# Who builds the one-hot tiles of the edge windows, and when the degree sum is taken: a GNN and FFN kernel

## The chip, the cores and the metric

The kernel runs on one core of a Trainium2 chip. The metric is the device time of one execution in microseconds (us). Five engines work side by side: TensorE (PE, with its weight loads as PEld), VectorE (DVE), ScalarE (ACT), GpSimd (POOL) and SyncE (SP, which issues DMAs). Each runs its own instruction stream in order, and they wait for each other by semaphores. Matmul results go to PSUM, eight banks of 512 fp32 columns. A hardware throttle grants TensorE's clock at one of two levels, 2.4 or 1.2 GHz.

## The reference

`x` has 1250 rows of 1024. 40,000 edges (src, dst) are sorted by dst; the dst are drawn as 1250·u², so low node numbers have far more edges.

```
def _sage_layer(h, edge_src, edge_dst, deg_inv, W_self, W_neigh, b):
    msg = h[edge_src]
    agg = jax.ops.segment_sum(msg, edge_dst, num_segments=h.shape[0])
    mean = agg * deg_inv[:, None]
    return h @ W_self + mean @ W_neigh + b
...
h = jax.nn.relu(_sage_layer(x, ..., W_self0, W_neigh0, b0))
out = _sage_layer(h, ..., W_self1, W_neigh1, b1)
...
x = x + gnn(layernorm(x));  x = x + ffn(layernorm(x))
```

The FFN is square(relu(x @ W_fc.T)) @ W_proj.T, 4096 wide, and its result drives five steps of a spiking neuron per element, whose spikes are counted. All of it is fp32.

## The kernel before, in words

The gather and the segment sum are turned into a product with a matrix of edge counts, at[src, dst] (1280×1280), built once and used by both layers. The nodes are cut in ten tiles of 128. The edges stand in 320 chunks of 125, one edge per partition. The dst nodes are cut in 40 windows of 32 nodes, and for each window only the chunks that may hold its edges are visited. The counts of a window are a sum of small matmuls over chunks: a one-hot of src within its tile (`src_hot`, 125×128, bf16) against a one-hot of (tile of src, dst in window) (`key_hot`, 125×320). Three chunks make a set, and there are three set buffers: set 0 is the head of a window, sets 1 and 2 are taken in turn by a loop, six chunks a round, whose bounds are read from memory at run time. So a window has 1 + 2·(rounds) sets.

- POOL builds the head set's `src_hot` (`head_of_window`, L603 to L611): it copies the six column scalars to `current`, then makes three one-hots.
- DVE builds the head set's `key_hot` and both one-hots of every loop set (L893 to L909).
- PE multiplies a set when its one-hots are ready and gives the buffer back by `hot_used` (L1258 to L1279). ACT copies the finished window out of PSUM, and SP stores four windows as one tile of `at`.

The stages in order are: a start, in which window 0 is built; A0, ten units of 48 matmuls (layer-norm rows times W_neigh0), with windows 1 to 9 each before the sixth of eight k-steps of a unit; S0, the same with W_self0, with windows 10 to 39, four to a unit, 12 dense matmuls apart (`WINDOW_SLOTS`, L63); G0, ten units in which a tile of `at` multiplies the A0 results (`aggregate`, 40 matmuls each); then the second layer in A1, S1 and G1, and the FFN. PE takes the windows in program order, so a window that isn't ready holds up the dense matmuls behind it.

At the start POOL also makes the low parts of two of the eight k-slices of the weights (`POOL_LOW`, L618 to L621), while DVE makes the other six (`low_of_w`).

In G0, DVE sums each tile of `at` over the sources (`sum_at`, L1032), PE turns that into a column of degrees by a tiny matmul (`degree`, L1349), and DVE takes its inverse (`inverse_degree`). `take_aggregate` then scales the unit's result by it. The row so made is transposed by PE (`turn_row`) within the next unit, after 28 of the 40 matmuls, and split in high and low part by ACT (`high_of_row`) and DVE (`low_of_row`, L951).

Of the kernel before, what the change touches and what calls it, by code (L numbers as in the profile page):

```python
# [21 lines left out]
TILES = (NODES + T - 1) // T  # L22
# [50 lines left out]
def gnn_ffn(nc, x, dst_cols, src_cols, dst_rows, w_self0, w_neigh0, b0, w_self1, w_neigh1, b1,  # L73
            w_fc, w_proj, out):
    with ExitStack() as ctx:
        def sem(name):
            return ctx.enter_context(nc.semaphore(name))
# [27 lines left out]
        def put_from(address, *what):  # L105
# [25 lines left out]
        w = put("w", [128, KD, 2, D], F32R)  # L131
# [14 lines left out]
        counts_tile, edge_col, iota, zero_w, current, src_hot, key_hot = put_from(  # L146
            at_at, ("counts_tile", [128, TILES, T], F32),
            ("edge_col", [P, 2, CHUNKS + PAD_CHUNKS], F32), ("iota", [128, WINDOW_COLS], F16), ("zero_w", [P, T], F16),
            ("current", [P, 2, SET], F32), ("src_hot", [P, 3, SET, 128], BF16),
            ("key_hot", [P, 3, SET, WINDOW_COLS], BF16))  # L150


# [70 lines left out]
        many_steps = sem("many_steps")  # L223
        many_ready = sem("many_ready")
        table_loaded = sem("table_loaded")
        current_ready = sem("current_ready")
        current_seen = sem("current_seen")
        src_hot_ready = sem("src_hot_ready")
        key_hot_ready = [sem(f"key_hot_ready{s}") for s in range(3)]
        hot_used = [sem(f"hot_used{s}") for s in range(3)]  # L230
        counts_summed = sem("counts_summed")
# [117 lines left out]
        def range_registers(engine, name):  # L349
            return [engine.alloc_register(f"{name}_{end}{j}") for j in range(2) for end in ("first", "end")]  # L350
# [224 lines left out]
        def _(pool):  # L575
# [21 lines left out]
            nc.gpsimd.tensor_copy(ident_narrow[:, :], ident[:, :]).then_inc(constants, 1)  # L597


            first_registers = range_registers(pool, "pool_pair0")  # L600
            registers = range_registers(pool, "pool")

            def head_of_window(w, first, end):  # L603
                pool.wait_ge(hot_used[HEAD_SET], w + 1)
                nc.gpsimd.tensor_copy(current[:, :, :], edge_col[:, :, ds(first - SET, SET)]).then_inc(current_ready, 1)  # L605
                pool.wait_ge(current_ready, w + 1)
                pool.sem_inc(current_seen, 1)
                for c in range(SET):
                    ins = nc.gpsimd.tensor_scalar(src_hot[:, HEAD_SET, c, :], iota[0:P, 0:128], current[:, 0, c:c + 1],  # L609
                                                  None, ALU.is_equal)  # L610
                ins.then_inc(src_hot_ready, 1)  # L611

            pool.wait_ge(edge_cols_ready, 2)
            pool.wait_ge(range_ready, 1)
            pool.wait_ge(constants, 14)
            ranges = load_ranges(pool, first_registers, 0)
            head_of_window(0, *ranges[0])
            for k in POOL_LOW:  # L618
                pool.wait_ge(w_high, k + 1)
                nc.gpsimd.tensor_tensor(w[:, k, LO, :], raw_w(k), w[:, k, HI, :].bitcast(F32),  # L620
                                        ALU.subtract).then_inc(w_low_pool, 1)  # L621
            head_of_window(1, *ranges[1])
            with pool.Fori(1, WINDOWS // 2) as pair:
                ranges = load_ranges(pool, registers, 2 * pair)
                for i in range(2):
                    head_of_window(2 * pair + i, *ranges[i])


            pool.wait_ge(pair_done, 2 * (G1 + TILES))
# [201 lines left out]
        def _(dve):  # L831
# [51 lines left out]
            nc.vector.tensor_copy(window_range[:, :].rearrange("p (t e) -> p e t", e=2),  # L883
                                  range_f[:, :, :]).then_inc(range_ready, 1)
            dve.wait_ge(range_ready, 1)
            dve.wait_ge(edge_cols_ready, 2)
            dve.wait_ge(constants, 14)

            visit = dve.alloc_register("dve_visit")
            dve.reg_mov(visit, 1)  # L890
            registers = range_registers(dve, "dve")

            def window_of_edges(v, first, end):  # L893
                dve.wait_ge(current_ready, v + 1)
                for c in range(SET):
                    ins = nc.vector.tensor_scalar(key_hot[:, HEAD_SET, c, :], iota[0:P, :], float(v * WINDOW_COLS),
                                                  current[:, 1, c:c + 1], ALU.add, ALU.is_equal)
                ins.then_inc(key_hot_ready[HEAD_SET], 1)
                with dve.Fori(first, end, LOOP_CHUNKS) as g:
                    for i, s in enumerate(LOOP_SETS):  # L900
                        dve.wait_ge(hot_used[s], visit)
                        for c in range(SET):
                            chunk = g + (SET * i + c)
                            nc.vector.tensor_scalar(src_hot[:, s, c, :], iota[0:P, 0:128],  # L904
                                                    edge_col[:, 0, ds(chunk, 1)], None, ALU.is_equal)
                            ins = nc.vector.tensor_scalar(key_hot[:, s, c, :], iota[0:P, :], float(v * WINDOW_COLS),  # L906
                                                          edge_col[:, 1, ds(chunk, 1)], ALU.add, ALU.is_equal)
                        ins.then_inc(key_hot_ready[s], 1)
                    dve.reg_add(visit, visit, 1)  # L909

            ranges = [None]
# [115 lines left out]
            def sum_at(n):  # L1027

                dve.wait_ge(at_in[n % 2], 16 * (n // 2 + 1))
                if n >= 1:  # L1030
                    dve.wait_ge(deg_done, n)
                nc.vector.tensor_reduce(at_sum[:, :], at_raw[n % 2][:, :, :].rearrange("p a d -> p d a"), AX.X,  # L1032
                                        ALU.add).then_inc(at_sum_ready, 1)

            def inverse_degree(n):
                dve.wait_ge(deg_done, n + 1)
                nc.vector.tensor_scalar(dinv[:, n:n + 1], bank[:, 4, n:n + 1], 1.0, None, ALU.max).then_inc(deg_steps, 1)
                dve.wait_ge(deg_steps, 2 * n + 1)
                nc.vector.reciprocal(dinv[:, n:n + 1], dinv[:, n:n + 1]).then_inc(deg_steps, 1)
# [29 lines left out]
            for n in range(TILES):  # L1069
                if n >= 1:  # L1070
                    take_aggregate(0, n - 1)
                    sum_at(n)
                if n < 2:
                    low_of_w(2, n)
                if n >= 1:
                    low_of_row(1, n - 1)
                inverse_degree(n)
                if 2 <= n < KD:
                    low_of_w(2, n)
            take_aggregate(0, TILES - 1)  # L1080
# [161 lines left out]
        def _(pe):  # L1242
# [13 lines left out]
            ranges = [None]  # L1256

            def products_of_set(v, s, use, start=False):  # L1258
                if s == HEAD_SET:
                    pe.wait_ge(src_hot_ready, use)  # L1260
# [85 lines left out]
            def degree(n):  # L1346

                pe.wait_ge(at_sum_ready, n + 1)
                nc.tensor.matmul(bank[:, 4, n:n + 1], at_sum[:, :], ones_col[:, :], start=True, stop=True).then_inc(deg_done, 1)  # L1349

            def aggregate(l, n):

                u, j = (G0, G1)[l] + n, n % 2

                def products(left, s, exact):
                    for b in (HI, LO):
                        for q in range(2):
                            right = z[:, s, b, q * HALF:(q + 1) * HALF]
                            ins = nc.tensor.matmul(bank[:, 2 * (u % 2) + q, :], left[j][:, s, :],  # L1359
                                                   right.bitcast(F32) if exact else right,  # L1360
                                                   start=(s == 0 and b == HI), stop=(s == TILES - 1 and b == LO))
                    return ins

                pe.wait_ge(at_in[j], 16 * (l * TILES // 2 + n // 2 + 1))
                wait_taken(pe, u - 2)
                with pe.If(few_edges):
                    for s in range(TURN_AT):
                        products(at, s, exact=False)
                if l == 0:
                    degree(n)  # L1370
                if n >= 1:
                    turn_row(l + 1, n - 1)
                with pe.If(few_edges):
                    for s in range(TURN_AT, TILES):
                        ins = products(at, s, exact=False)
                    ins.then_inc(pair_done, 2)
                with pe.If(many_edges):
                    for s in range(TILES):
                        ins = products(at_raw, s, exact=True)
                    ins.then_inc(pair_done, 2)  # L1380

            for n in range(TILES):
                aggregate(0, n)
            dense(A1, 0, {1: lambda: turn_row(1, TILES - 1)})
            for p in range(1, TILES):
# [122 lines left out]
```

## Time and profile before

| | |
|---|---|
| three executions | 1688.68, 1689.42, 1694.26 us; median 1689.42 |
| profiled execution | 1694.26 us, its span 1692.5 us |
| PE busy | 1632.8 us, 96% of the span |
| DVE, ACT, POOL busy | 941.1, 382.7, 108.0 us |
| chain that ended last | PE 90%, DVE 4% |
| mean granted clock | 0.988 of 2.4 GHz |

Busy shares are averages over stages with different limits. The start ends at 48.5 us, A0 and the first unit of S0 at 225.9, the windows of S0 at about 346, S0 at 365 and G0 at about 465; these are the stretches to read.

### The profile page before, as it was taken

To read this page: it belongs to the slowest core of one execution; us is meant where nothing else is said; L and a number is where in the kernel's file an instruction comes from. 1 tells how busy PE (TensorE), PEld (TensorE's weight loads), DVE (VectorE), ACT (ScalarE), POOL (GpSimd) and SP (SyncE) were. 2 spreads that over 40 slices of the span, in tenths; PEclk is the share of its full clock that TensorE was granted. 3 is DMA by queue.
4 is the path that set the end of the run, shared out by engine and by line. 5 is a ranking of instruction groups with operands and counts; after the bars stand their busy time and mean duration, and the time that the engine had idled before them with its cause. 6 is when DMAs were issued, how large, how long until landed. Compare 5 with 4: busy or idle time off the path is not lost.

```text
span 1692.5 us, 22023 instructions
## 1 busy us (share of the span) xinstructions
PE 1632.8 (96%) x7761; PEld 1362.1 (80%) x7764; DVE 941.1 (56%) x1876; ACT 382.7 (23%) x594; POOL 108.0 (6%) x192
## 2 busy tenths in 40 slices
PE   4888999999999999999999999999999999999997
PEld 1666777788888888788898998989989888888884
DVE  8766599845511322356343433433434588888768
ACT  2111121101111200012221311312313222222348
POOL 3011134500000000001000000000001000000000
PEclk9999999999999999999999999999999999999998
DMA  3322143357552454447511211202204233322321
GB/s 148 140 110 87 38 159 134 132 187 262 209 193 100 163 184 173 155 164 231 211 64 36 99 50 50 99 25 74 91 33 149 100 112 112 111 109 104 113 96 47
DMA packets 55918, 205.36 MB, mean 121 GB/s; under 512 B 5330, under 2 KB 13852, under 8 KB 50340
## 3 DMA queue, kind: packets, MB, share of 16 engines
q1 hardware_dynamic: 53524, 191.76, 31.9%
q0 software_dynamic: 2320, 12.58, 1.9%
q8 instruction: 50, 0.82, 0.2%
q14 instruction: 24, 0.20, 0.0%
HBM read 153.85 MB, written 50.47 MB: 121 GB/s over the span
## 4 chain that ended last, share of the span: by engine, by line
PE 90%; DVE 4%; issue 2%; ACT 2%; DMA 1%; DVEq 0%; SPq 0%; ACTq 0%
PE bank L1316 26%; PE bank L1410 25%; PE bank L1429 24%; PE bank L1359 10%; PE bank L1263 3%; PE bank L1289 2%; DVE key_hot L906 1%; DVE src_hot L904 1%; ACT spikes L811 1%; DMA fc_raw<-w_fc 1%; ACT sign L824 0%; DMA pr_raw<-w_proj 0%; DVE lif_a L1218 0%; DVE stats L921 0%; DVE lif_c L1212 0%
## 5 line engine op out<-in xcount | busy, mean ns | idle before, releaser
L1316 PE MATMUL bank<-w,xt 128*128 128x512 f32 x1920 | 455.1, 396 | 1.4 <-DVE w L966 1.4
L1410 PE MATMUL bank<-x2t,fc_w 128*128 128x384 f32 (+1 forms) x2304 | 441.3, 352 | 3.9 <-ACT relu L776 3.9
L1410 PEld LDWEIGHTS bank<-x2t,fc_w 128*128 128x128 f32 x2304 | 414.2, 189 | 29.3 <-DVE fc_w L1103 3.7
L1316 PEld LDWEIGHTS bank<-w,xt 128*128 128x128 f32 x1920 | 361.2, 190 | 77.1 <-issue 1.7
L1429 PE MATMUL bank<-pr_w,hid 128*128 128x512 f32 (+1 forms) x1824 | 418.8, 390 | 0.0
L1429 PEld LDWEIGHTS bank<-pr_w,hid 128*128 128x128 f32 (+1 forms) x1824 | 338.2, 185 | 75.5
L1177 DVE TENSOR_TENSOR y<-y,bank 128x512 f32<-128x512 f32 (+1 forms) x152 | 104.2, 687 | 215.2 <-PE bank L1429 215.2
L1359 PE MATMUL bank<-z,at 128*128 128x512 f32 x800 | 189.0, 395 | 0.0
L1359 PEld LDWEIGHTS bank<-z,at 128*128 128x128 f32 x800 | 150.3, 190 | 30.8
L771 ACT ACTIVATE pr_w<-pr_raw 128x1024 fp32r<-128x1024 f32 x64 | 67.1, 1049 | 363.8 <-PE bank L1429 360.8
L1120 DVE TENSOR_TENSOR square<-relu 128x384 f32<-128x384 f32 (+1 forms) x96 | 56.9, 592 | 143.3 <-ACT relu L776 143.3
L1263 PE MATMUL bank<-key_hot,src_hot 125*128 125x320 bf16 x474 | 87.7, 325 | 27.0 <-DVE key_hot L906 22.9
L906 DVE TENSOR_SCALAR key_hot<-iota,edge_col 125x320 bf16<-125x320 f16 x354 | 110.1, 311 | 0.0
L904 DVE TENSOR_SCALAR src_hot<-iota,edge_col 125x128 bf16<-125x128 f16 x354 | 95.2, 269 | 16.3 <-PE bank L1263 15.8
L776 ACT ACTIVATE relu<-bank 128x384 f32<-128x384 f32 (+1 forms) x96 | 49.8, 519 | 226.6 <-PE bank L1410 226.6
L1263 PEld LDWEIGHTS bank<-key_hot,src_hot 125*128 125x128 bf16 x474 | 41.5, 102 | 70.2 <-DVE key_hot L906 42.6
L1103 DVE TENSOR_TENSOR fc_w<-fc_raw,fc_w 128x1024 fp32r<-128x1024 f32 x64 | 78.2, 1222 | 27.0 <-ACT fc_w L766 15.1
L960 DVE TENSOR_TENSOR z<-bank,z 128x1024 fp32r<-128x1024 f32 x20 | 24.5, 1224 | 116.2 <-ACT z L678 116.2
L1114 DVE TENSOR_TENSOR pr_w<-pr_raw,pr_w 128x1024 fp32r<-128x1024 f32 x64 | 78.0, 1219 | 1.6 <-ACT pr_w L771 1.6
L609 POOL TENSOR_SCALAR src_hot<-iota,current 125x128 bf16<-125x128 f16 x120 | 76.9, 653 | 8.2 <-POOL current L605 8.2
L1020 DVE TENSOR_TENSOR rows<-bank,bias 128x1024 f32<-128x1024 f32 x20 | 24.4, 1219 | 87.4 <-PE bank L1316 87.4
L766 ACT ACTIVATE fc_w<-fc_raw 128x1024 fp32r<-128x1024 f32 x63 | 65.9, 1046 | 10.0 <-DMA fc_raw<-w_fc 10.0
(125 smaller groups left out, 842.8 us busy)
## 6 DMA issues: line engine op xcount, KB each, us to landing
fc_raw<-w_fc SPq DMA_DIRECT2D x64, 512.0 KB, 4.4
pr_raw<-w_proj SPq DMA_DIRECT2D x64, 512.0 KB, 3.5
xt<-xt_dram SPq DMA_DIRECT2D x24, 1024.0 KB, 5.0
xt_dram<-xt SPq DMA_DIRECT2D x18, 1024.0 KB, 4.3
at<-at_dram SPq DMA_DIRECT2D x20, 640.0 KB, 5.4
part_dram<-rows SPq DMA_DIRECT2D x20, 512.0 KB, 3.8
rows<-part_dram SPq DMA_DIRECT2D x20, 512.0 KB, 4.5
rows<-x SPq DMA_DIRECT2D x18, 512.0 KB, 5.0
```

What stands on the lines that cost most here:

```text
L609: ins = nc.gpsimd.tensor_scalar(src_hot[:, HEAD_SET, c, :], iota[0:P, 0:128], current[:, 0, c:c + 1], None, ALU.is_equal)
L771: nc.scalar.activation(pr_of(j)[:, HI, :], pr_raw[:, j % 2, :], ACT.Copy).then_inc(pr_high, 1)
L904: nc.vector.tensor_scalar(src_hot[:, s, c, :], iota[0:P, 0:128], edge_col[:, 0, ds(chunk, 1)], None, ALU.is_equal)
L906: ins = nc.vector.tensor_scalar(key_hot[:, s, c, :], iota[0:P, :], float(v * WINDOW_COLS), edge_col[:, 1, ds(chunk, 1)], ALU.add, ALU.is_e ...
L1103: nc.vector.tensor_tensor(fc_w[:, q, :, LO, :], fc_raw[:, q, :, :], fc_w[:, q, :, HI, :].bitcast(F32), ALU.subtract).then_inc(fc_low, 1)
L1114: nc.vector.tensor_tensor(pr_of(j)[:, LO, :], pr_raw[:, j % 2, :], pr_of(j)[:, HI, :].bitcast(F32), ALU.subtract).then_inc(pr_low, 1)
L1177: nc.vector.tensor_tensor(part, part, bank[0:height, 2 * (n % 2) + q, :], ALU.add).then_inc(y_added, 1)
L1263: ins = nc.tensor.matmul(bank[:, 4 + v % 2, 0:WINDOW_COLS], src_hot[:, s, c, :], key_hot[:, s, c, :], start=(start and c == 0), stop=False)
L1316: ins = nc.tensor.matmul(bank[:, 2 * (u % 2) + q, :], xt[j][:, a, k, :], w[:, k, b, q * HALF:(q + 1) * HALF], start=(k == 0 and m == 0), s ...
L1359: ins = nc.tensor.matmul(bank[:, 2 * (u % 2) + q, :], left[j][:, s, :], right.bitcast(F32) if exact else right, start=(s == 0 and b == HI) ...
L1410: ins = nc.tensor.matmul(bank[:, 4 + (c if g == 0 else j % 2), 0:n], fc_w[:, j % 2, k, a, :], x2t[g][:, k, v, c0:c0 + n], start=(k == 0 an ...
L1429: ins = nc.tensor.matmul(bank[0:height, 2 * (n % 2) + q, :], hid_of(g, j)[:, a, n * T:n * T + height], pr_of(j)[:, v, q * HALF:(q + 1) * H ...
```

## The change

The change has two parts. In the windows, POOL now makes `src_hot` for every set and not only for the head; per set it copies the scalars to a `current` buffer of that set and then makes the three one-hots. DVE makes only `key_hot`, and takes its scalars from `current`. In G0, PE's `degree(n)` stands ahead of `aggregate(0, n)` and no longer between its 28th and 29th matmul, DVE's `inverse_degree(n)` moves up in its round, and `sum_at(n + 1)` is made a round ahead, after `low_of_row(1, n - 1)`.

```diff
-            ("current", [P, 2, SET], F32), ("src_hot", [P, 3, SET, 128], BF16),
+            ("current", [P, 3, 2, SET], F32), ("src_hot", [P, 3, SET, 128], BF16),
...
-            def head_of_window(w, first, end):
+            def src_one_hots(s, chunk, use):
+                nc.gpsimd.tensor_copy(current[:, s, :, :], edge_col[:, :, ds(chunk, SET)]).then_inc(current_ready[s], 1)
+                pool.wait_ge(current_ready[s], use)
+                pool.sem_inc(current_seen[s], 1)
+                for c in range(SET):
+                    ins = nc.gpsimd.tensor_scalar(src_hot[:, s, c, :], iota[0:P, 0:128], current[:, s, 0, c:c + 1], None,
+                                                  ALU.is_equal)
+                ins.then_inc(src_hot_ready[s], 1)
+
+            def window_of_edges(w, first, end):
                 pool.wait_ge(hot_used[HEAD_SET], w + 1)
...
+                src_one_hots(HEAD_SET, first - SET, w + 1)
+                with pool.Fori(first, end, LOOP_CHUNKS) as g:
+                    for i, s in enumerate(LOOP_SETS):
+                        pool.wait_ge(hot_used[s], visit)
+                        src_one_hots(s, g + SET * i, visit)
+                    pool.reg_add(visit, visit, 1)
...
-            head_of_window(0, *ranges[0])
+            window_of_edges(0, *ranges[0])
             for k in POOL_LOW:
...
+            def key_one_hots(v, s, use):
+                dve.wait_ge(current_ready[s], use)
+                for c in range(SET):
+                    ins = nc.vector.tensor_scalar(key_hot[:, s, c, :], iota[0:P, :], float(v * WINDOW_COLS),
+                                                  current[:, s, 1, c:c + 1], ALU.add, ALU.is_equal)
+                ins.then_inc(key_hot_ready[s], 1)
+
...
-                        dve.wait_ge(hot_used[s], visit)
-                        for c in range(SET):
-                            chunk = g + (SET * i + c)
-                            nc.vector.tensor_scalar(src_hot[:, s, c, :], iota[0:P, 0:128],
-                                                    edge_col[:, 0, ds(chunk, 1)], None, ALU.is_equal)
...
                 if n >= 1:
                     take_aggregate(0, n - 1)
-                    sum_at(n)
+                inverse_degree(n)
                 if n < 2:
                     low_of_w(2, n)
                 if n >= 1:
                     low_of_row(1, n - 1)
-                inverse_degree(n)
+                if n + 1 < TILES:
+                    sum_at(n + 1)
                 if 2 <= n < KD:
                     low_of_w(2, n)
...
-                if l == 0:
-                    degree(n)
...
             for n in range(TILES):
+                degree(n)
                 aggregate(0, n)
```

The first place is POOL's program from window 0 to the weights' low parts. Here is the kernel before:

```order
L605 COPY current<-edge_col 125x6
L609 TENSOR_SCALAR src_hot<-iota,current 125x128 x3
L620 TENSOR_TENSOR w<-w_landing,w 128x1024 x2
L605 ISA
L605 COPY current<-edge_col 125x6
L609 TENSOR_SCALAR src_hot<-iota,current 125x128 x3
```

And the changed kernel at the same place:

```order
L606 COPY current<-edge_col 125x6
L610 TENSOR_SCALAR src_hot<-iota,current 125x128 x3
L617 UNCONDITIONAL_BRANCH
L606 ISA
L606 COPY current<-edge_col 125x6
L610 TENSOR_SCALAR src_hot<-iota,current 125x128 x3
L606 ISA
L606 COPY current<-edge_col 125x6
L610 TENSOR_SCALAR src_hot<-iota,current 125x128 x3
L621 ISA
L617 COMPARE_AND_BRANCH
L630 TENSOR_TENSOR w<-w_landing,w 128x1024 x2
```

The loop of window 0 with its two sets a round now stands between the head and the two low parts of the weights (L630), and each window carries such a loop.

The second place is DVE's program in G0, in the rounds of n = 1 and n = 2 (rows_71 and rows_72 are the targets of `take_aggregate`, xt_67 and xt_68 those of `low_of_row`). Before:

```order
L1049 SCALAR_TENSOR_TENSOR rows_71<-bank,dinv,rows_69 128x1024
L1032 TENSOR_REDUCE at_sum<-at_75 128x128
L966 TENSOR_TENSOR w<-w_raw,w 128x1024
L951 SCALAR_TENSOR_TENSOR xt_67<-bank,xt_67 128x512 x2
L1037 TENSOR_SCALAR dinv<-bank 128x1
L1039 RECIPROCAL dinv<-dinv 128x1
L1049 SCALAR_TENSOR_TENSOR rows_72<-bank,dinv,rows_70 128x1024
L1032 TENSOR_REDUCE at_sum<-at_74 128x128
```

And in the changed kernel:

```order
L1054 SCALAR_TENSOR_TENSOR rows_71<-bank,dinv,rows_69 128x1024
L1042 TENSOR_SCALAR dinv<-bank 128x1
L1044 RECIPROCAL dinv<-dinv 128x1
L971 TENSOR_TENSOR w<-w_raw,w 128x1024
L956 SCALAR_TENSOR_TENSOR xt_67<-bank,xt_67 128x512 x2
L1037 TENSOR_REDUCE at_sum<-at_74 128x128
L1054 SCALAR_TENSOR_TENSOR rows_72<-bank,dinv,rows_70 128x1024
```

The reduction that follows `take_aggregate` before (for the unit PE is in) now follows `low_of_row` (for the unit after it).

The third place is PE's program at units 1 and 2 of G0. Before:

```order
L1359 MATMUL bank<-z,at_75 128x512 x28
L1366 UNCONDITIONAL_BRANCH
L1349 MATMUL bank<-ones_col,at_sum 128x1
L1289 MATMUL bank<-ident,rows_71 128x128 x8
L1373 COMPARE_AND_BRANCH
L1359 MATMUL bank<-z,at_75 128x512 x12
```

And in the changed kernel:

```order
L1354 MATMUL bank<-ones_col,at_sum 128x1
L1371 COMPARE_AND_BRANCH
L1364 MATMUL bank<-z,at_75 128x512 x28
L1371 UNCONDITIONAL_BRANCH
L1294 MATMUL bank<-ident,rows_71 128x128 x8
L1376 COMPARE_AND_BRANCH
L1364 MATMUL bank<-z,at_75 128x512 x12
```

The degree matmul (L1349, now L1354) moved from behind the 28 matmuls to the head of the unit.

## Rows read from the trace of the kernel before

**Rows 1.** The page: busy time (share of span) and instructions; one costly group.
```profile
PE 1632.8 (96%) x7761; PEld 1362.1 (80%) x7764; DVE 941.1 (56%) x1876; ACT 382.7 (23%) x594; POOL 108.0 (6%) x192
...
L1263 PE MATMUL bank<-key_hot,src_hot 125*128 125x320 bf16 x474 | 87.7, 325 | 27.0 <-DVE key_hot L906 22.9
```

**Rows 2.** Busy time by stretch (length, engines, clock, DMA): the windows of S0.
```profile
225.90:346.00 120.10, 120.10 (x650) 90.29 (x650) 107.75 (x443) 12.69 (x29) 59.29 (x116) 1.00 0.41 143
```

**Rows 3.** Instructions that write src_hot: duration ns min/median/max, first and last start.
```profile
L609 POOL TENSOR_SCALAR src_hot<-iota,current x120: 591/604/808, 11.1 to 343.0; 125x128 bf16<-125x128 f16 x120
```

**Rows 4.** Busy time by stretch of DVE's src_hot instructions alone (x counts them).
```profile
0.00:46.00 46.00, 15.77 (x54) 1.00 0.36 136
46.00:88.00 42.00, 6.00 (x24) 0.92 0.41 150
88.00:108.00 20.00, 4.46 (x18) 0.91 0.21 80
108.00:204.00 96.00, 18.19 (x72) 0.98 0.19 73
```

**Rows 5.** Timeline of the start: start us, us, engine, line, xcount, [idle before, releaser].
```profile
20.02 3.14 PE L1263 MATMUL bank<-key_hot,src_hot 125*128 125x320 bf16 x9 [3.01 <-DVE key_hot L896]
...
25.17 2.45 DVE L906 TENSOR_SCALAR key_hot<-iota,edge_col 125x320 bf16<-125x320 f16 x1
25.18 4.64 POOL L620 TENSOR_TENSOR w<-w_landing,w 128x1024 fp32r<-128x1024 f32 x2 [12.30 <-ACT w L685]
...
45.97 1.28 DVE L954 TENSOR_TENSOR xt<-bank,xt 128x512 fp32r<-128x512 f32 x2
...
48.53 0.77 PE L1316 MATMUL bank<-w,xt 128*128 128x512 f32 x1 [1.43 <-DVE w L966]
```

**Rows 6.** Timeline of A0: window 1, and dense matmuls after windows 2 and 3.
```profile
71.00 1.40 PE L1263 MATMUL bank<-key_hot,src_hot 125*128 125x320 bf16 x9
72.15 2.20 POOL L609 TENSOR_SCALAR src_hot<-iota,current 125x128 bf16<-125x128 f16 x3 [0.21 <-POOL current L605]
73.49 0.58 PE L1263 MATMUL bank<-key_hot,src_hot 125*128 125x320 bf16 x3 [1.09 <-DVE key_hot L906]
74.65 0.58 PE L1263 MATMUL bank<-key_hot,src_hot 125*128 125x320 bf16 x3 [0.58 <-DVE key_hot L906]
...
99.47 7.13 PE L1316 MATMUL bank<-w,xt 128*128 128x512 f32 x24
...
116.89 5.74 PE L1316 MATMUL bank<-w,xt 128*128 128x512 f32 x24
```

**Rows 7.** Busy time by stretch, within window 1; the third number from the end is the granted clock.
```profile
75.20:78.60 3.40, 2.41 (x9) 0.84 (x9) 3.33 (x19) 0.00 (x0) 0.00 (x0) 0.50 0.00 0
```

**Rows 8.** Timeline of S0: windows 10 and 39 on PE, and a head set.
```profile
225.90 1.40 PE L1263 MATMUL bank<-key_hot,src_hot 125*128 125x320 bf16 x9
...
234.84 0.19 POOL L605 COPY current<-edge_col 125x6 f32 x1 [1.94 <-PE bank L1263]
235.06 0.87 DVE L896 TENSOR_SCALAR key_hot<-iota,current 125x320 bf16<-125x320 f16 x3 [0.57 <-POOL current L605]
235.23 1.76 POOL L609 TENSOR_SCALAR src_hot<-iota,current 125x128 bf16<-125x128 f16 x3 [0.20 <-POOL current L605]
...
344.61 1.40 PE L1263 MATMUL bank<-key_hot,src_hot 125*128 125x320 bf16 x9
```

**Rows 9.** Timeline of G0: its entry, and unit 1 from the transposes on.
```profile
363.76 2.47 DVE L1032 TENSOR_REDUCE at_sum<-at 128x128 f32<-128x1280 f32 x1 [8.20 <-DMA at<-at_dram]
365.02 6.52 PE L1359 MATMUL bank<-z,at 128*128 128x512 f32 x28
...
380.86 1.07 PE L1289 MATMUL bank<-ident,rows 128*128 128x128 f32 x8
381.69 9.35 PE L1359 MATMUL bank<-z,at 128*128 128x512 f32 x40
382.22 1.29 DVE L951 SCALAR_TENSOR_TENSOR xt<-bank,xt 128x512 fp32r<-128x512 f32 x2 [2.85 <-ACT xt L670]
```

More of the change, by code:

```diff
@@ L225, in gnn_ffn @@
         table_loaded = sem("table_loaded")
-        current_ready = sem("current_ready")
-        current_seen = sem("current_seen")
-        src_hot_ready = sem("src_hot_ready")
+        current_ready = [sem(f"current_ready{s}") for s in range(3)]
+        current_seen = [sem(f"current_seen{s}") for s in range(3)]
+        src_hot_ready = [sem(f"src_hot_ready{s}") for s in range(3)]
         key_hot_ready = [sem(f"key_hot_ready{s}") for s in range(3)]
@@ L597, in _ @@
             nc.gpsimd.tensor_copy(ident_narrow[:, :], ident[:, :]).then_inc(constants, 1)
+            visit = pool.alloc_register("pool_visit")
+            pool.reg_mov(visit, 1)
             first_registers = range_registers(pool, "pool_pair0")
             registers = range_registers(pool, "pool")
-            def head_of_window(w, first, end):
-                pool.wait_ge(hot_used[HEAD_SET], w + 1)
-                nc.gpsimd.tensor_copy(current[:, :, :], edge_col[:, :, ds(first - SET, SET)]).then_inc(current_ready, 1)
-                pool.wait_ge(current_ready, w + 1)
-                pool.sem_inc(current_seen, 1)
-                for c in range(SET):
-                    ins = nc.gpsimd.tensor_scalar(src_hot[:, HEAD_SET, c, :], iota[0:P, 0:128], current[:, 0, c:c + 1],
-                                                  None, ALU.is_equal)
-                ins.then_inc(src_hot_ready, 1)
+            def src_one_hots(s, chunk, use):
[7 more added lines that the diff above has]
+            def window_of_edges(w, first, end):
+                pool.wait_ge(hot_used[HEAD_SET], w + 1)
+                src_one_hots(HEAD_SET, first - SET, w + 1)
[4 more added lines that the diff above has]
+                    pool.reg_add(visit, visit, 1)
             pool.wait_ge(edge_cols_ready, 2)
@@ L621, in _ @@
                                         ALU.subtract).then_inc(w_low_pool, 1)
-            head_of_window(1, *ranges[1])
+            window_of_edges(1, *ranges[1])
             with pool.Fori(1, WINDOWS // 2) as pair:
@@ L625, in _ @@
                 for i in range(2):
-                    head_of_window(2 * pair + i, *ranges[i])
+                    window_of_edges(2 * pair + i, *ranges[i])
             pool.wait_ge(pair_done, 2 * (G1 + TILES))
@@ L885, in _ @@
             dve.wait_ge(range_ready, 1)
-            dve.wait_ge(edge_cols_ready, 2)
             dve.wait_ge(constants, 14)
@@ L891, in _ @@
             registers = range_registers(dve, "dve")
-            def window_of_edges(v, first, end):
[L894 to L898, printed above, removed]
-                with dve.Fori(first, end, LOOP_CHUNKS) as g:
-                    for i, s in enumerate(LOOP_SETS):
-                        dve.wait_ge(hot_used[s], visit)
-                        for c in range(SET):
-                            chunk = g + (SET * i + c)
-                            nc.vector.tensor_scalar(src_hot[:, s, c, :], iota[0:P, 0:128],
-                                                    edge_col[:, 0, ds(chunk, 1)], None, ALU.is_equal)
-                            ins = nc.vector.tensor_scalar(key_hot[:, s, c, :], iota[0:P, :], float(v * WINDOW_COLS),
-                                                          edge_col[:, 1, ds(chunk, 1)], ALU.add, ALU.is_equal)
-                        ins.then_inc(key_hot_ready[s], 1)
+            def key_one_hots(v, s, use):
[4 more added lines that the diff above has]
+                ins.then_inc(key_hot_ready[s], 1)
+            def window_of_edges(v, first, end):
+                key_one_hots(v, HEAD_SET, v + 1)
+                with dve.Fori(first, end, LOOP_CHUNKS) as g:
+                    for s in LOOP_SETS:
+                        key_one_hots(v, s, visit)
                     dve.reg_add(visit, visit, 1)
@@ L1258, in products_of_set @@
             def products_of_set(v, s, use, start=False):
-                if s == HEAD_SET:
-                    pe.wait_ge(src_hot_ready, use)
+                pe.wait_ge(src_hot_ready[s], use)
                 pe.wait_ge(key_hot_ready[s], use)
```

## The prediction, made before the changed kernel was run

> **What bounds the kernel now.** I read the page's first section, then the busy time by stage, then the timelines of the start, of one window in A0, of the windows in S0 and of a unit in G0. The page shows PE busy for 1632.8 of 1692.5 us [rows 1], so what keeps PE from its next matmul lengthens the run, and what frees another engine does so only where PE waits for that engine. In the windows of S0 PE is busy for all of the 120.1 us, DVE for 107.8, POOL for 59.3 [rows 2]: DVE is close behind PE, and POOL has about half its time left. On average DVE's relief looks free; whether it is, POOL's time per set decides.
>
> How many sets there are: L1263 has 474 matmuls [rows 1], 158 sets of three. DVE's one-hots of src count the loop sets: 54 in window 0, then 24, 18 and 72 [rows 4]. Six go to a round, so window 0 has 9 rounds (19 sets), window 1 has 4 (9 sets), window 2 has 3 (7 sets), windows 3 to 8 have 2 each (5 sets). The remaining 158 - 19 - 9 - 7 - 30 = 93 sets are 31 windows of three, 9 to 39.
>
> **POOL's price of a set.** In S0 the copy starts at 234.84, the first one-hot at 235.23, and three take 1.76 us: 0.39 + 1.76 = 2.15. DVE's three key one-hots run beside them, 0.2 us behind the copy [rows 8], as they will in each set after. That is why I take this row. Its lower bound is the same: no one-hot took less than 591 ns, while the longest took 808 [rows 3]. The upper one is the row with DVE's two kinds of one-hot beside it, 2.20 for three [rows 6], so 2.6 a set. Overheads of loop and range load aren't seen for POOL: below by 0, above by the 1.94 us that POOL idles before the copy at 234.84 [rows 8], into which a range load of a pair fits. I take 0.55 a window.
>
> Removed from DVE are 354 one-hots. They are worth nothing where POOL is later than DVE was.
>
> **The start.** PE's first set is at 20.02 [rows 5]. POOL has head, set 1 and set 2 ready by then, for it starts as early as before. 16 sets are late: from the release of set 1, about 21.9, 16 x 2.15 and 8 loop turns of 0.16 end at 57.6. DVE's last key ends a little earlier, about 56.6. Before, DVE's loop ended at 45.97 [rows 5], with a stall in it: one key one-hot took 2.45 us where POOL's first product of w started, 4.64 us for the two [rows 5]. That stall goes, but those two now start at 57.6, where DVE goes from its low part of a row (1.28 us [rows 5]) to w's low parts. If the first holds DVE's w part, that starts at 59.9 and PE's dense matmuls at 61.2, against 48.53 [rows 5]: 12.7 us. Without it 10.7; held by both, 15. I take 12.7. The Trainium skill (SBUF — State Buffer, on its two separate sides) says that DVE with two SBUF inputs and GpSimd take one shared port pair by an exclusive lock for a whole instruction; by it the term is 12.7 or 15. The trace has the one stall above for it, with a one-input operation. The two slices that POOL makes are wanted only at the end of the unit and are hidden.
>
> **A0, windows 1 to 8.** The first three sets lie ready in both kernels. Window 1 starts at 71.00; one-hots of its fourth set begin at 72.15 and PE has that set at 73.49, the next at 74.65, 1.16 apart [rows 6]. With POOL the fourth is ready at about 72.2 + 2.15 = 74.35, 0.86 later, and each after it loses another 2.15 - 1.16 = 1.0. Window 1 (six late sets) loses 5.9, window 2 (four) 3.9, windows 3 to 8 (two each) 1.86 each, 11.2: together 21.0. Window 9 has three sets, all ready.
>
> The clock adds to it. In window 1 the granted clock was 0.50, the lower level, from 75.2 to 78.6, after sets with waits between [rows 7], and the 24 dense matmuls behind window 2 took 7.13 where those behind window 3 took 5.74 [rows 6]. Before, three of eight windows were so hit. The waits get longer in all eight: five more times about 1.6 is 8 us. Bounds 0 and 15.
>
> **S0, windows 10 to 39.** Window 10 starts at 225.90 and window 39 at 344.61 [rows 8]: 118.7 / 29 = 4.09 us a window, all of it PE's. POOL needs 3 x 2.15 + 0.55 = 7.0. It can be ahead by one window, no more, since there are three buffers. Then it works without a break and PE waits for it: 29 x (7.0 - 4.09) = 84.4 us. The lower bound with no overhead is 29 x 2.36 = 68; the upper, with 2.6 a set, 29 x (8.35 - 4.09) = 124. PE's waits of nearly 3 us can bring the lower clock here too. That costs nothing as long as PE has the 7 us: even at half speed all the way its part is 2 x 4.09 = 8.2, at most 1.2 a window more, 35 in all. As PE would then be busy all the time, and the clock rises when it is, I put down nothing.
>
> **G0.** Degree(0) now stands before the first product and waits for `sum_at(0)`. That starts when the DMA has landed, 363.76, and takes 2.47, to 366.2; PE's products started at 365.02 [rows 9]: 1.3 us with a hand-over of 0.1. Degree(1) is free, for `sum_at(1)` stands in a round without a row to split. From degree(2) on `sum_at(n + 1)` is queued behind `low_of_row(n - 1)`, and that row is turned only inside unit n. In the rows: transposes at 380.86, `low_of_row` 382.22 + 1.29 = 383.5, then 2.47 makes 386.0, seen by PE at 386.1. PE's remaining 12 of the 40 matmuls from 381.69 (9.35 us) end at 384.5 [rows 9]. So PE waits 1.6 us at the head of units 2 to 9, 8 x 1.6 = 12.8. G0 costs 14.1. `take_aggregate` follows a low part of w and the late sum, some 3 us later than before, but its row is wanted by PE only 28 matmuls into the unit, so nothing comes on top. Bounds: 0, if the sum is somehow early, and 18. Nothing is gained, as the degree matmul itself is the same.
>
> **Sum.** 12.7 + 21.0 + 8 + 84.4 + 14.1 = 140.2. On the profiled execution (1694.26, span 1692.5) that gives 1834.5. The median is 4.84 lower: 1830. From G0's end on nothing differs.
>
> **Rivals.**
>
> *POOL slower than the S0 row.* If POOL's one-hots meet DVE's as at 72.15 [rows 6], a set costs 2.6: S0 grows by 39, the 22 late sets of A0 and the 16 of the start by 0.45 each, 17. 1886; halfway 1858. For it: the mean of POOL's one-hots was above their minimum, and DVE's `take_self` can shift the keys once a unit. Against it: DVE makes only half as much, and right behind the copy. Chance 0.2, with a slow POOL loop (1 us more a window is 29 us) in it.
>
> *The clock rules S0.* PE stays at the lower level between waits, so a window costs up to 8.2: 1830 + up to 35 = 1865. Against it is that full work raises it. Chance 0.12.
>
> *G0 is hidden.* Should the sum be done in time, 14 us go: 1816. Against it stand the rows of unit 1. Chance 0.06.
>
> *POOL keeps up with PE.* The point is 4.09 / 3 = 1.36 us a set. Below it S0 costs nothing and PE no longer waits for DVE at the start; with sets at 1.0 to 1.1 window 0 loses its 4.6 us stall and some 2 us more, A0 2 us. If also G0 is at its bound of 0, this gives 1681. No row is near: three one-hots alone need 3 x 0.59 [rows 3]. The Trainium skill (GPSIMD Engine Reference, Engine selection) calls one-input work on GpSimd roughly line-rate. By that, 128 elements would be about as quick as on DVE, which is this rival; the trace disagrees, with 591 ns at least against the 0.27 us that DVE's instructions average in the first stretch of [rows 4] (15.77 us for 54, stall included). Chance 0.02.
>
> **How the numbers follow.** The forecast has 0.6, with a range of its own of 1805 to 1855. The rivals above it go to 1886, the one below to 1816. Leaving out 0.1 on each side gives 1800 to 1878. A difference of 0.3% (5 us) is what a measurement can tell. Faster 0.02 from the last rival, the same 0.01 from cases between it and the others, slower 0.97.
>
> **What would show it.** POOL busy without gaps through the windows of S0, copies about 2.15 to 2.3 apart, a window each 7.0, and PE's waits there ending on POOL's `src_hot`. The first dense matmul at about 61. In A0, L1263 waits of about 1.6 for each late set. In G0, the degree matmul starting right after `sum_at` ends, and eight waits of 1.6 on DVE. A window period of 4.1 to 5 would prove the forecast wrong, as would dense matmuls at half clock through S0, or a degree matmul without a wait.

## The result and the profile after

The changed kernel takes 1815.5 us (median of four), against 1691.5 for the kernel before in the same series: a ratio of 1.073, with a 95% interval of 1.069 to 1.077. Forecast were 1830 and a range of 1800 to 1878. The profiled execution has a span of 1817.1 us, 124.6 more than before. This execution took 1819.3 us, 3.8 above its median, and the profiled one of the kernel before 2.8 above its.

The page of the changed kernel; the busy times, two rows of the 40 slices, the chain, and the groups that answer to those in [rows 1]:

```profile
PE 1669.6 (92%) x7761; PEld 1373.8 (76%) x7764; DVE 896.1 (49%) x1522; ACT 383.4 (21%) x594; POOL 342.4 (19%) x664
...
POOL 7755558999000000000010000000000000000000
PEclk9978899999999999999999999999999999999998
...
PE 77%; POOL 9%; issue 6%; DVE 4%; ACT 2%; DMA 2%; POOLq 1%; SPq 0%; ACTq 0%; DVEq 0%
...
L610 POOL TENSOR_SCALAR src_hot<-iota,current 125x128 bf16<-125x128 f16 x474 | 291.4, 628 | 32.2 <-POOL current L606 32.2
...
L1268 PE MATMUL bank<-key_hot,src_hot 125*128 125x320 bf16 x474 | 100.7, 337 | 103.8 <-POOL src_hot L610 100.6
```

DVE has 45 us less to do and that bought nothing. POOL has 234 us more, at 0.9 and over in slices 8 to 10, and is now 9% of the chain that ended last. PE's idle time before L1268 rose from 27.0 to 103.8 us, and POOL's `src_hot` releases nearly all of it, where DVE's `key_hot` did before [rows 1].

The same execution by stretch (length, busy time of PE, PEld, DVE, ACT, POOL, then the granted clock, DMA share, GB/s): A0 with the first unit of S0, the windows of S0, the rest of S0, G0, and all behind it.

```profile
59.30:272.60 213.30, 178.22 (x756) 134.83 (x756) 106.34 (x282) 34.76 (x63) 116.39 (x209) 0.85 0.22 81
272.60:457.00 184.40, 137.24 (x648) 91.46 (x648) 84.68 (x269) 12.72 (x29) 165.51 (x348) 0.95 0.26 94
457.00:477.40 20.40, 19.43 (x87) 15.74 (x85) 3.67 (x3) 2.56 (x3) 0.00 (x0) 1.00 0.48 175
477.40:590.00 112.60, 103.04 (x489) 83.70 (x490) 55.71 (x65) 15.47 (x24) 0.00 (x0) 1.00 0.55 202
590.00:1817.00 1227.00, 1209.50 (x5714) 1040.29 (x5715) 610.77 (x799) 306.88 (x460) 14.31 (x11) 0.99 0.31 112
```

In the windows of S0 PE was busy throughout before [rows 2]; now it is for 137 of 184 us while POOL is for 166. By starts on PE's timeline the difference is made up so:

| stretch | before | after | longer by | forecast |
|---|---|---|---|---|
| first dense matmul | 48.53 | 59.37 | 10.8 | 12.7 |
| to window 10 | 177.4 | 213.3 | 35.9 | 29.0 |
| windows of S0, dense work behind 10 to dense work behind 39 | 118.7 | 183.2 | 64.5 | 84.4 |
| from there to A1's first matmul | 119.9 | 133.6 | 13.8 | 14.1 |

The sum is 125.0; behind it nothing differs by more than 0.4.

The timeline of the changed kernel in S0, on PE and POOL, is that of one window:

```profile
275.55 0.19 POOL L606 COPY current<-edge_col 125x6 f32 x1
275.94 1.76 POOL L610 TENSOR_SCALAR src_hot<-iota,current 125x128 bf16<-125x128 f16 x3 [0.20 <-POOL current L606]
277.65 0.19 POOL L606 COPY current<-edge_col 125x6 f32 x1
...
283.14 0.58 PE L1268 MATMUL bank<-key_hot,src_hot 125*128 125x320 bf16 x3
284.07 0.58 PE L1268 MATMUL bank<-key_hot,src_hot 125*128 125x320 bf16 x3 [0.35 <-POOL src_hot L610]
286.18 0.58 PE L1268 MATMUL bank<-key_hot,src_hot 125*128 125x320 bf16 x3 [1.52 <-POOL src_hot L610]
...
286.62 2.97 PE L1321 MATMUL bank<-w,xt 128*128 128x512 f32 x12
```

POOL's copies are 2.10 us apart, without a gap, over loop turns and window ends alike. PE finds the first set ready, waits 0.35 for the second and 1.52 for the third. One window takes 6.31 us, three times 2.10.

### The profile page after: what moved, and what is told of

It reads as the page before. It is cut to its first block, busy times and chain, and to the rows that moved or that the text cites. A ratio compares the mean times of both kernels' runs of the same rounds, so it can differ in the third digit from the quotient of the medians.

```text
span 1817.1 us, 21946 instructions
## 1 busy us (share of the span) xinstructions
PE 1669.6 (92%) x7761; PEld 1373.8 (76%) x7764; DVE 896.1 (49%) x1522; ACT 383.4 (21%) x594; POOL 342.4 (19%) x664
## 4 chain that ended last, share of the span: by engine, by line
PE 77%; POOL 9%; issue 6%; DVE 4%; ACT 2%; DMA 2%; POOLq 1%; SPq 0%; ACTq 0%; DVEq 0%
PE bank L1414 23%; PE bank L1433 22%; PE bank L1321 21%; PE bank L1364 8%; POOL src_hot L610 8%; PE bank L1294 1%; PE bank L1268 1%; DVE at_sum L1037 1%; ACT spikes L821 1%; POOL current L606 1%; DMA fc_raw<-w_fc 1%; DVE xt L956 1%; ACT sign L834 0%; DMA at<-at_dram 0%; ACT xt L680 0%
## 5 line engine op out<-in xcount | busy, mean ns | idle before, releaser
L1321 PE MATMUL bank<-w,xt 128*128 128x512 f32 x1920 | 475.5, 408 | 2.5 <-DVE w L971 2.5
L1321 PEld LDWEIGHTS bank<-w,xt 128*128 128x128 f32 x1920 | 376.3, 198 | 84.5 <-issue 2.8
L610 POOL TENSOR_SCALAR src_hot<-iota,current 125x128 bf16<-125x128 f16 x474 | 291.4, 628 | 32.2 <-POOL current L606 32.2
L905 DVE TENSOR_SCALAR key_hot<-iota,current 125x320 bf16<-125x320 f16 x474 | 130.8, 334 | 160.3 <-POOL current L606 159.5
L1268 PE MATMUL bank<-key_hot,src_hot 125*128 125x320 bf16 x474 | 100.7, 337 | 103.8 <-POOL src_hot L610 100.6
L1268 PEld LDWEIGHTS bank<-key_hot,src_hot 125*128 125x128 bf16 x474 | 38.2, 103 | 161.1 <-POOL src_hot L610 136.0
L640 POOL MEMSET y<- 128x6144 f32 x1 | 5.2, 5242 | 458.9 <-PE bank L1364 458.9
```

Source lines behind the costliest of these rows:

```text
L610: ins = nc.gpsimd.tensor_scalar(src_hot[:, s, c, :], iota[0:P, 0:128], current[:, s, 0, c:c + 1], None, ALU.is_equal)
L1321: ins = nc.tensor.matmul(bank[:, 2 * (u % 2) + q, :], xt[j][:, a, k, :], w[:, k, b, q * HALF:(q + 1) * HALF], start=(k == 0 and m == 0), s ...
```

## The experiments

### Each part alone

`windows_only` has the change in the windows and G0 as before. `degree_only` has the other part:

```diff
             for n in range(TILES):
+                degree(n)
                 aggregate(0, n)
...
-                    sum_at(n)
+                inverse_degree(n)
...
-                inverse_degree(n)
+                if n + 1 < TILES:
+                    sum_at(n + 1)
```

> The change's window part alone; G0 as before. Theory (the terms of start, A0 and S0 add up and are independent of G0): the changed kernel's profile puts the first product of G0 112.7 us later than before (477.68 against 365.02), 1.3 us of that by the degree's wait, so about 1691 + 111 = 1802, and G0 itself as long as before (100.7 us from first product to the first of A1). Rival (the two parts overlap, a later window part would hide the degree's wait): the window part alone costs all 124 us, about 1815.

Measured: 1800.6 us against 1689.8, a ratio of 1.066 (95% interval 1.064 to 1.068), 110.8 us more. The theory stands; the rival's 124 does not.

> The change's G0 part alone; windows as before. Theory (PE waits for the late sum, 1.2 us of idle plus hand-over at the entry and at the head of eight units): the time grows by about 13.8 us, to 1705, with eight waits of PE on at_sum. Rival (the wait comes only because the window part has shifted DMAs or DVE): no change, within 3 us of before.

Measured: 1705.4, 1.0089 (1.0072 to 1.0105), 15.6 us more, where 13.8 (1705) were expected; the interval covers both. So the wait needs only the G0 part, with the windows as they were, and the two parts add up: 110.8 + 15.6 = 126.4 against the 124.0 of both. PE's timeline of `degree_only` in G0:

```profile
373.20 0.38 PE L1350 MATMUL bank<-ones_col,at_sum 128*128 128x1 f32 x2 [1.04 <-DVE at_sum L1032]
...
382.62 0.28 PE L1350 MATMUL bank<-ones_col,at_sum 128*128 128x1 f32 x2
...
394.22 0.38 PE L1350 MATMUL bank<-ones_col,at_sum 128*128 128x1 f32 x2 [1.19 <-DVE at_sum L1032]
```

A wait of 1.04 at the entry, none in unit 1, 1.19 in unit 2 (and so in 3 to 9): where the prediction had them. A unit takes 11.67 us here against 10.15 before, so it loses 1.5, more than the 1.2 that the matmul idles. The weight load ahead of that matmul waits too (in the changed kernel up to 1.6 us for `at_sum`), which is the likely rest.

### The sum ahead of the row

```diff
                 if n < 2:
                     low_of_w(2, n)
+                if n + 1 < TILES:
+                    sum_at(n + 1)
                 if n >= 1:
                     low_of_row(1, n - 1)
-                if n + 1 < TILES:
-                    sum_at(n + 1)
```

> The changed kernel, but DVE makes the next tile's degree sum ahead of the low part of the row and not behind it. Theory (the sum is late because it is queued behind low_of_row, which waits for the turn inside the same unit): the eight waits go and one of about 1.3 at the entry stays; 12 us less than the changed kernel, about 1803. Rival (the sum is late because of the DMA that brings the tile, or because the degree stands ahead of the products at all): the waits stay near 1.2 us each and the time near 1815.

Measured: 1805.9 us (1.0689, 1.067 to 1.071), 9.6 less than the changed kernel, 12 expected. The two times are from different series; the traces say the same, for from the last window's dense work to A1 it takes 124.2 us where the changed kernel takes 133.6. Its timeline in G0, DVE and PE:

```profile
495.97 2.46 DVE L1037 TENSOR_REDUCE at_sum<-at 128x128 f32<-128x1280 f32 x1 [3.34 <-DMA at<-at_dram]
498.83 1.29 DVE L956 SCALAR_TENSOR_TENSOR xt<-bank,xt 128x512 fp32r<-128x512 f32 x2 [0.40 <-ACT xt L680]
...
501.13 0.28 PE L1354 MATMUL bank<-ones_col,at_sum 128*128 128x1 f32 x2
...
530.20 2.48 DVE L1037 TENSOR_REDUCE at_sum<-at 128x128 f32<-128x1280 f32 x1 [4.70 <-DMA at<-at_dram]
...
532.73 0.38 PE L1354 MATMUL bank<-ones_col,at_sum 128*128 128x1 f32 x2 [0.47 <-DVE at_sum L1037]
```

The degree matmul of 501.13 has no wait. Three later ones wait again, 0.47, 0.18 and 0.32: DVE now idles until the tile's DMA has landed (4.70 us before the sum of 530.20), and the sum ends just as PE wants it. So the queue order on DVE was the cause of the eight waits, and the DMA is next behind it; that is the part of the rival that holds. The wait at the entry stays, 1.01 us.

### One one-hot less in each set

`two_ops` is `windows_only` with one one-hot less in each set on POOL. PE multiplies the third chunk with the second's one-hot, so the counts, and with them the result, are not the right ones; only the time is of use.

```diff
-                for c in range(SET):
+                for c in range(2):
                     ins = nc.gpsimd.tensor_scalar(src_hot[:, s, c, :], ...
...
-                    ... src_hot[:, s, c, :], key_hot[:, s, c, :],
+                    ... src_hot[:, s, min(c, 1), :], key_hot[:, s, c, :],
```

> The window part alone, but POOL makes only two of the three one-hots of a set, and the third chunk is multiplied with the second's one-hot of src, so the counts are not the edges'. Theory (POOL's number of operations sets the pace, 0.39 for copy and hand-over plus 0.57 for each one-hot): a set takes 1.53 us instead of 2.10, a window of S0 4.6 us instead of 6.31, so S0's windows cost 15 us over before and not 64.5; about 1735 to 1740 in all. Rival (PE's or DVE's answer to POOL, the hand-over between three engines, is in the loop too): a window stays above 5 us.

Measured: 1719.9 us in a single run, 30 more than before. A window of S0 takes 4.58 us, three times 1.53, and the windows of S0 14.4 more than before. That is the theory: POOL alone sets the pace. As an operation and its 128 elements go together here, the run doesn't tell which of the two POOL's time follows. Its total of 1735 to 1740 was too high: the start and A0 shrank as well, so window 10 starts at 238.50, 12.6 later than before [rows 8] and not the 46.8 of the changed kernel.

### Half the one-hots on POOL

```diff
-                    for i, s in enumerate(LOOP_SETS):
-                        pool.wait_ge(hot_used[s], visit)
-                        src_one_hots(s, g + SET * i, visit)
+                    pool.wait_ge(hot_used[1], visit)
+                    src_one_hots(1, g, visit)
```

DVE makes both one-hots of set 2 as before; G0 is as before.

> The kernel before, but POOL makes the src one-hots of the head and of loop set 1, DVE those of loop set 2 and all keys; G0 as before. Theory (POOL pays 2.10 us a set and is late only where it exceeds the other engines): a window of S0 takes 2 x 2.10 = 4.21 instead of 4.09 us, 3.5 us in all; at the start a round of two sets takes 2.1 to 2.2 instead of 2.41 and the 4.6 us stall of DVE goes, while the low parts of w collide with DVE's (2.3): about 5 less; A0 within 2 of before. About 1689, same as before. Rival (DVE's and POOL's one-hots slow each other, 2.6 us a set): a window takes 4.9 or more and the kernel is 15 to 30 us slower than before.

Measured: 1715.3 us, 1.0146 (1.0127 to 1.0165), 25.5 slower than before. The size is the rival's, but its mechanism isn't there: a window takes 4.47 us and not 4.9. The timeline of POOL and PE at the start, and POOL's in S0:

```profile
25.29 0.19 POOL L606 COPY current<-edge_col 125x6 f32 x1 [1.20 <-PE bank L1275]
25.68 1.76 POOL L610 TENSOR_SCALAR src_hot<-iota,current 125x128 bf16<-125x128 f16 x3 [0.20 <-POOL current L606]
27.50 1.78 PE L1275 MATMUL bank<-key_hot,src_hot 125*128 125x320 bf16 x6 [1.57 <-POOL src_hot L610]
28.64 0.19 POOL L606 COPY current<-edge_col 125x6 f32 x1 [1.20 <-PE bank L1275]
...
52.33 0.98 PE L1275 MATMUL bank<-key_hot,src_hot 125*128 125x320 bf16 x3 [3.73 <-DVE key_hot L918]
...
260.75 0.26 POOL L606 COPY current<-edge_col 125x6 f32 x1 [0.26 <-PE bank L1275]
...
262.93 0.19 POOL L606 COPY current<-edge_col 125x6 f32 x1
...
265.05 0.19 POOL L606 COPY current<-edge_col 125x6 f32 x1
...
267.26 0.18 POOL L606 COPY current<-edge_col 125x6 f32 x1
...
269.74 0.19 POOL L606 COPY current<-edge_col 125x6 f32 x1 [0.33 <-PE bank L1275]
```

At the start three one-hots take 1.76 still, so nothing slows them, but a round takes 3.35 and not 2.1. POOL has one loop buffer here. It idles 1.20 until PE has used the set, while PE waits 1.57 for POOL's next; with two buffers of its own, as in the changed kernel, it doesn't wait between sets. At the end of window 0 the low parts of w hold DVE's last one-hots, and PE waits 3.73. The first dense matmul is at 54.75 (6.2 late), A0 takes 5.5 more, and a window of S0 4.47 (10.9 in all). In S0 the buffer explains only a part: head and loop set take turns there, POOL waits about 0.3 once in two windows, and its copies are else 2.1 to 2.2 apart. That two sets of POOL need more than a window's 4.09 us is the rest. All this is read from the waits; no kernel with a third buffer was run.

### The two low parts of w later

```diff
             for k in POOL_LOW:
+                pool.wait_ge(w_low, KD - len(POOL_LOW))
                 pool.wait_ge(w_high, k + 1)
```

> The kernel before, with one wait more: POOL makes its two low parts of w only when DVE has made its six. Theory (before, POOL's first of them holds DVE within window 0 for 4.6 us in all, on the path of PE): window 0 ends and the dense matmuls start 4.5 us earlier, at 44.0, and the two low parts are ready at about 54, ahead of the sixth k-step: 1685. Rival (they then come too late for the unit, or hold DVE elsewhere): PE waits for w_low_pool in unit 0 and the gain is under 2 us.

Measured: 1684.8 us, 0.9969 (0.9958 to 0.9979): 5 us faster than before, the first version that beats both kernels. Its timeline:

```profile
43.76 2.90 PE L1317 MATMUL bank<-w,xt 128*128 128x512 f32 x6 [1.44 <-DVE w L967]
...
49.37 4.75 POOL L621 TENSOR_TENSOR w<-w_landing,w 128x1024 fp32r<-128x1024 f32 x2 [36.70 <-DVE w L967]
...
50.78 0.99 DVE L982 TENSOR_TENSOR many<-many 1x1 f32<-1x1 f32 x1
```

The dense matmuls start at 43.76, 4.8 us earlier than in [rows 5], and PE has no wait for the two slices. The collision has moved: it now hits a DVE operation on one element, which takes 0.99 where it took 0.15, and nobody waits for it.

> Both edits of the two kernels before it in this list, half and late_low. Theory: the collision of the low parts of w at the end of window 0 goes as well, 2.3 us: about 1687; the start of the dense matmuls at 41 to 42 us. Rival (POOL's one-hots with DVE's beside them at 2.6 us a set): as in half, 15 to 30 us slower than before.

This kernel has the edits of `half` and `late_low`. Measured: 1712.6, 1.0126 (1.0108 to 1.0145). The dense matmuls start at 50.51, 4.2 earlier than in `half`, and a window of S0 still takes 4.46. The expected 1687 failed with the expectation on `half`; the 22.8 us over before lie in the rival's 15 to 30, but with the causes found in `half` and not with sets of 2.6 us.

### PE kept busy in its waits

```diff
+                if s != HEAD_SET:
+                    for _ in range(4):
+                        nc.tensor.matmul(bank[:, 4 + v % 2, 0:WINDOW_COLS], zero_w[:, :], iota[0:P, :], start=False,
+                                         stop=False)
                 pe.wait_ge(src_hot_ready[s], use)
```

> The changed kernel with four matmuls of zeros (320 columns, they add nothing) ahead of each loop set, in the time in which PE would wait for POOL. Theory (in A0 the lower clock comes from PE's waits between late sets, and costs 13.9 us more than before): the granted clock stays at 2.4 GHz in A0, the 24 dense matmuls behind a window take 5.7 instead of 7.8 to 8.2 us, and the whole is 14 to 17 us shorter than the changed kernel, about 1800; the sets come no earlier, 2.10 us apart, and S0 stays at 6.31 a window. Rival (the clock follows something else, or the added work delays the sets): the dense matmuls stay at 7.9 or the windows grow, and the time is 1815 or above.

Measured: 1803.8 us (1.067, 1.065 to 1.069), 11.7 under the changed kernel (10.0 if each is taken against the kernel before in its own series), for 14 to 17 expected. From the first dense matmul to window 10 the mean granted clock is 0.97 where the changed kernel has 0.85. First the changed kernel behind windows 1 and 3, then `filler` behind window 1:

```profile
95.66 8.24 PE L1321 MATMUL bank<-w,xt 128*128 128x512 f32 x24
...
140.89 7.84 PE L1321 MATMUL bank<-w,xt 128*128 128x512 f32 x24
```

```profile
87.52 0.58 PE L1272 MATMUL bank<-key_hot,src_hot 125*128 125x320 bf16 x3 [0.97 <-POOL src_hot L610]
...
89.61 0.58 PE L1272 MATMUL bank<-key_hot,src_hot 125*128 125x320 bf16 x3 [0.97 <-POOL src_hot L610]
...
96.35 5.72 PE L1325 MATMUL bank<-w,xt 128*128 128x512 f32 x24
```

The late sets are still 2.1 apart, and seven of the eight dense stretches behind windows 1 to 8 are back at 5.7; the one behind window 5 took 7.22. So the clock's share of A0 is caused by the waits, and matmuls that add nothing remove nearly all of it. The first dense matmul is 0.9 later, which takes a part of the gain. The expected gain was also sized on the changed kernel's profiled execution, in which the clock cost more than in others (see A0 below).

The last kernel puts three such matmuls behind loop set 1 in windows 1 to 8, on top of `late_low`:

```diff
                 ins.then_inc(hot_used[s], 1)
+                if s == 1 and 1 <= v < TILES - 1:
+                    for _ in range(3):
+                        nc.tensor.matmul(bank[:, 4 + v % 2, 0:WINDOW_COLS], zero_w[:, :], iota[0:P, :], start=False,
+                                         stop=False)
```

> The kernel before with late_low's wait, and three matmuls of zeros (320 columns, they add nothing) behind each product of loop set 1 in windows 1 to 8. Theory (the lower clock in A0 comes from PE's waits between late sets, also in the kernel before, where it made three stretches of 24 dense matmuls take 6.60, 7.13 and 7.35 us): these stretches take 5.7 and the time is 3 to 4 us under late_low's 1684.8, about 1681. Rival (the filling is too little, or delays the release of the buffers): the clock still falls, or windows 1 to 8 take longer than 9.16, 6.53 and 4.09 us, and the time is 1684.8 or above.

Measured: 1684.7 us, 0.9957 (0.9944 to 0.9971), faster than both kernels, but not separable from `late_low`; 1681 was expected. In its profile all dense stretches of A0 take 5.71 to 5.75 and the last dense stretch of S0 starts at 336.1 against 339.0 in `late_low`, the 3 us expected. Later the granted clock drops once more than there, between 800 and 820 us (0.83 in that stretch), in the FFN. The gain up to S0 is measured in one profile of each; whether it lasts to the end stays open.

## Why the prediction was right, and where its terms were off

**The bound.** Right. POOL is the bound in the windows of S0, busy for 165.5 of its 184.4 us, its sets one behind the other, and PE's waits end on POOL's `src_hot`.

**The start, 10.8 for 12.7.** The mechanism is in the trace: the loop ends, and DVE's first two low parts of w collide with POOL's two. The changed kernel at this place:

```profile
54.07 1.76 POOL L610 TENSOR_SCALAR src_hot<-iota,current 125x128 bf16<-125x128 f16 x3 [0.20 <-POOL current L606]
55.80 5.65 POOL L630 TENSOR_TENSOR w<-w_landing,w 128x1024 fp32r<-128x1024 f32 x2
...
55.88 6.65 DVE L971 TENSOR_TENSOR w<-w_raw,w 128x1024 fp32r<-128x1024 f32 x2
...
59.37 2.90 PE L1321 MATMUL bank<-w,xt 128*128 128x512 f32 x6 [2.50 <-DVE w L971]
```

The same two of DVE in the kernel before:

```profile
47.17 2.35 DVE L966 TENSOR_TENSOR w<-w_raw,w 128x1024 fp32r<-128x1024 f32 x2
```

Two low parts take DVE 6.65 us, where two took 2.35 before and POOL's two 4.64 [rows 5]. That is what alternating operations of the two engines add up to, 2.3 of POOL, 1.2 of DVE. PE starts behind the first of DVE's, one POOL operation later than without. By the exclusive lock of the Trainium skill's page SBUF — State Buffer (its two separate sides) the term had two values, and the trace agrees with the smaller. What was 1.8 too high is the end of the loop, 55.80 and not 57.6: a loop turn costs POOL nothing (I had 0.16 each), and a set takes 2.10 and not 2.15.

**A0, 35.9 for 29.0.** The late sets came nearly as worked out: window 3 takes 6.31 us to its dense matmuls where it took 4.09, and over windows 1 to 8 it is 5.6 + 4.0 + 6 x 2.2 = 22.9, for 21.0. The term that is off is the clock's, 13.9 for 8. I had five more drops at 1.6 (the drop in [rows 6] is 1.4). All eight windows are hit, as forecast, but harder: the 24 dense matmuls behind each take 7.8 to 8.2 us, 2.1 to 2.5 over the 5.7 of full speed, where the three drops before cost 0.9 to 1.6. The last part, -0.9, is unit 0, which is shorter.

This size belongs to one execution. `windows_only` has the same windows, and its profiled execution took A0 so (first dense matmul, the dense work behind window 3, window 10):

```profile
59.23 2.90 PE L1320 MATMUL bank<-w,xt 128*128 128x512 f32 x6 [2.50 <-DVE w L971]
...
138.19 5.74 PE L1320 MATMUL bank<-w,xt 128*128 128x512 f32 x24
...
266.15 1.40 PE L1267 MATMUL bank<-key_hot,src_hot 125*128 125x320 bf16 x9
```

That is 206.9 us, 29.5 more than before, and in `sum_before_row` it is 207.3. In both the stretch behind window 3 escaped the drop, the others were hit less, 6.8 to 7.9 us, and the clock's part is about 8, as forecast. So the clock costs A0 between about 8 and 14 us, depending on the execution.

**S0, 64.5 for 84.4.** This is the term that was mis-sized most, and it lies below the bound of 68 that I called lowest. Two sizes in it failed. I took 0.55 us a window for loop and range load, out of an idle time of 1.94 before a copy; it is 0, no gap is seen at either (16 us). And the set is 2.10: from one copy to the next, not from a copy to the end of the last one-hot (4 us), since instructions overlap by 0.05. The bound was wrong because I took a duration for a distance. That PE's lower clock costs nothing here was right: 0.95 granted over the stretch, period unchanged.

**G0, 13.8 for 14.1.** Right in place, count and size: entry and eight units. Unit 1 is free.

**The total.** Start, S0 and G0 were together 22.1 us too high and A0, in this execution, 6.9 too low. That the forecast is only 15 off is in part luck: errors of opposite sign.

**Rivals.** POOL at 2.6 us a set and the ruling clock did not come; nor did a hidden G0. POOL keeping up would have needed 1.36 us a set. `two_ops` at 1.53 misses it and still loses 14 us in S0, which fits that point: 3 x 1.53 is 0.5 over 4.09, 29 times. On the Trainium skill's sentence that one-input work is roughly line-rate on GpSimd (GPSIMD Engine Reference, Engine selection) the trace stays at no: 593 ns at least for 128 elements, over 474 one-hots. DVE's average in the forecast should read 0.29 us (15.77 / 54) and not 0.27, which changes nothing.

Of DVE's relief the prediction said that it is worth nothing where POOL is later, and so it is: DVE idles 159.5 us for POOL's `current` up to the end of S0's windows.

## What to carry to other kernels

An engine that is 6% busy is not free capacity for work between two engines that run in step: compare its time for one hand-over unit (here 2.10 us a set) with the step of the pipeline (4.09 / 3 = 1.36), and read that time from start to start. Before giving an engine a share of a chain, count the buffers it can work ahead in; with one it pays its time and the user's one after the other. A result that PE needs at the head of a unit must not stand on another engine behind something that PE makes only inside the unit before.

## What the runs showed of the hardware

- Two-input fp32 operations of DVE and POOL on SBUF ran one at a time: 6.65 us for DVE's two beside POOL's, 2.35 alone. Even a one-element DVE operation with two inputs took 0.99 instead of 0.15. One-hots, which read one tensor, were held as well: 2.45 us for one of DVE's beside POOL's first product of w [rows 5], and 2.4 us for each of two of POOL's in the changed kernel, right behind window 0, beside DVE's low parts of w.
- POOL's loop turns, register loads and dynamic addresses did not show at all between its instructions: 2.10 from copy to copy inside a loop and over a window's end.
- Short waits of PE between small matmuls can cost more than themselves. In A0 waits of 1.1 to 2.0 us brought the granted clock to the lower level, in the changed kernel behind all eight windows, for 13.9 us above the waits (about 8 in `windows_only`); matmuls of zeros in the same waits took seven of the eight dense stretches back to 5.7 us. In S0 waits of 0.35 and 1.52 us a window did so only now and then (0.95 over the stretch), and there it cost nothing, as POOL was later anyway.
